# GpSimd's queue in the last sample, the first units of a convolution, and the turning of the first expert rows in another order

### Which function is being tuned?

```python
theta, phi, g = (xf @ W + b for W, b in ...)              # 32 features each
x = x + softmax(theta @ phi.T) @ g @ W_out + b_out         # per sample, 1024 x 1024
t = x as tokens
q, k, v = split(ln(t) @ w_qkv.T)                           # 8 heads of 32
k1 = softmax(q @ k_l.T); k2 = softmax(q_l @ k_l.T); k3 = softmax(q_l @ k.T)
t = t + (k1 @ (pinv(k2) @ (k3 @ v))) @ w_out.T + b_out
xf = ln(t)                                                 # all 4096 tokens
probs = softmax(xf @ W_gate); top 2 of 16 with their gates
y = t + sum over experts e: gate_e * (gelu(xf @ W1[e]) @ W2[e])
```

### What was edited?

GpSimd: the last two writes of cells of a sample's routing come at the end of the next sample's head pass, and no longer between the first spreads of inverses; the first two expert gathers are issued two tiles earlier and together, ahead of that step's deviation, and the third and the fourth where the first two were. The table that they need (token_of) is made one step earlier on VectorE. TensorE turns the first two blocks of rows ahead of the last tiles' steps and no longer behind them, and VectorE copies them there; ScalarE's Gelu (with its table) comes before the copy of the last unit, and both first expert weights are staged ahead of the copy of the last sample's rows. In the convolutions of samples 1 to 3, TensorE turns the upper half of the normed rows before the first unit, in place of one of three rounds of filler transposes, and the gate before the third unit's scores; VectorE copies g before the second maximum and the logits before the fifth.

```diff
@@ -473,6 +473,8 @@
                     write_cells(i - 1, 2 * (s - 1))
                     pool.wait_ge(t_act, i * UNITS + NT + s + 1)
                     write_cells(i - 1, 2 * (s - 1) + 1)
+                for n in range(2 * NT - 2, 2 * NT):
+                    write_cells(i - 1, n)
 
             def gather_cells(k, landed):
 
@@ -520,24 +522,24 @@
                 for t in range(NT + 3):
                     if t < NT:
                         spread_inverses(t)
-                    if i >= 1 and t < 2:
-                        write_cells(i - 1, 2 * NT - 2 + t)
                     if i == B - 1 and t == 2:
                         pool.wait_ge(starts_made, 1)
                         pool.wait_ge(cells_written, 16 * 2 * EARLY)
                         gather_cells(0, early_cells_in)
+                    if i == B - 1 and t == NT - 3:
+
+                        pool.wait_ge(tokens_ready, 1)
+                        pool.wait_ge(gates_stored, 16)
+                        pool.wait_ge(xn2_stored, 16 * 3 * (B - 1))
+                        pool.wait_ge(q_mm, B * 4)
+                        for n in range(2):
+                            gather(n)
                     if t >= 3:
                         pool.wait_ge(x2_done, i * NT + t - 3 + 1)
                         apart(pool, "pool")
                         deviation(t - 3, i).then_inc(dev2_ready, 1)
-                    if i == B - 1 and t == NT - 2:
-
-                        pool.wait_ge(tokens_ready, 1)
-                        pool.wait_ge(gates_stored, 16)
-                        pool.wait_ge(xn2_stored, 16 * 3 * (B - 1))
-                        pool.wait_ge(q_mm, B * 4)
-                    if i == B - 1 and NT - 2 <= t < NT + 2:
-                        gather(t - (NT - 2))
+                    if i == B - 1 and NT - 2 <= t < NT:
+                        gather(t - (NT - 2) + 2)
                 pool_steps.close()
 
             def gather_ahead(n):
@@ -994,23 +996,22 @@
                 if i >= 1:
                     turn_g(i)
                     bulk_done(19, i - 1)
-                    awake(2, 3)
+                    awake(2, 2)
+                    turn_high(i - 1)
                 for s in range(NT + 2):
                     for k in range(2):
                         if s < NT:
                             turn_probs(s, k)
+                    if s == 2 and i >= 1:
+                        gate_turned(i - 1)
                     for k in range(2):
                         if s + 2 < NT:
                             scores(s + 2, k)
-                    if s == 0 and i >= 1:
-                        turn_high(i - 1)
                     if s == 1:
                         pe.wait_ge(g_ready, i + 1)
                         if i >= 1:
 
                             bulk_done(23, i - 1)
-                    if s == 2 and i >= 1:
-                        gate_turned(i - 1)
                     if s == NT:
                         awake(5, 2)
                     if 1 <= s <= NT:
@@ -1179,14 +1180,18 @@
                         queries(3)
                     if s == 4 and i == B - 1:
                         early_turned()
+                    more = i + 1 < B
+                    if s == NT and not more:
+                        turn_rows(1, 0, 7)
                     if 1 <= s <= NT:
                         values(2 * NT + s - 1)
+                    if s == NT - 1 and not more:
+                        turn_rows(0, 0, 6)
                     if 1 <= s < NT:
                         turn_inverses(s)
                     if s >= 2:
                         finish(2 * NT + s - 2)
 
-                    more = i + 1 < B
                     if s == NT - 2 and more:
                         pe.wait_ge(x_loaded, (i + 2) * 16)
                         turn(16, xs, 0)
@@ -1200,8 +1205,6 @@
                         turn_low(i)
                     if s == NT and not more:
                         turn_low(i)
-                        for n in range(2):
-                            turn_rows(n, 0, 6 + n)
 
             pe.wait_ge(tables_ready, 1)
 
@@ -1395,6 +1398,8 @@
                 for s in range(NT):
                     if s + 1 < NT:
                         exponentials(2 * NT + s + 1)
+                    elif i == B - 1:
+                        act.activation(warm[:], zero_col[:], ACT.Gelu)
                     turned(2 * NT + s)
                     if s == NT - 2 and i + 1 < B:
                         bulk(17, x0T[:, 1, 0:512])
@@ -1425,11 +1430,10 @@
                 if ahead(i, u, 2):
                     stage_w1(n + 2, p, True)
 
-            act.activation(warm[:], zero_col[:], ACT.Gelu)
             act.wait_ge(tables_ready, 1)
-            stage_w1(0, 0, False)
+            for n in range(2):
+                stage_w1(n, n, False)
             bulk(19, xT[:, 1, 0:512], j=B - 1)
-            stage_w1(1, 1, False)
 
             def late_gates_out():
 
@@ -1783,19 +1787,21 @@
                         either(i)
                         counted(i)
 
+                if i >= 1:
+                    g_out(i)
                 maxima(1)
                 if i == 0:
                     for n in range(2, 4):
                         prepared(n)
-                g_out(i)
+                    g_out(i)
                 dve.wait_ge(xb_ready, i + 1)
                 for s in range(NT + 2):
-                    if s + 2 < NT:
-                        maxima(s + 2)
                     if s == 0 and i >= 1:
                         bulk(22, xT[:, 0, 512:1024], j=i - 1)
                     if s == 2 and i >= 1:
                         logits_out(i - 1)
+                    if s + 2 < NT:
+                        maxima(s + 2)
                     if s == 1 and i >= 1:
                         gate_out(i - 1)
                     if s >= 2:
@@ -1914,10 +1920,10 @@
                     dve.tensor_scalar(slot_i[:, sure], PS[:, 1, D:D + SURE], -1.0, None, ALU.add)
                     dve.tensor_copy(expert_row[0:1, 0, :], PS[0:1, 1, D + P:D + P + BW]).then_inc(cells_read, 1)
                     dve.wait_ge(cells_read, 1)
+                    dve.tensor_scalar(token_of[:, sure], slot_i[:, sure], 1, None, ALU.logical_shift_right).then_inc(tokens_ready, 1)
 
                 def early_tables():
 
-                    dve.tensor_scalar(token_of[:, sure], slot_i[:, sure], 1, None, ALU.logical_shift_right).then_inc(tokens_ready, 1)
                     dve.tensor_scalar(row_of[:, sure], slot_i[:, sure], 1, None, ALU.logical_shift_right)
                     dve.tensor_copy(expert_of[0:1, sure], expert_row[0:1, 0, sure])
                     for u in range(2):
@@ -1976,6 +1982,8 @@
                         if more:
                             bulk(20, x0T[:, 0, 512:1024])
                         out_t(2 * NT + s - 1)
+                        if not more:
+                            rows_turned(1, 1, 1, 7)
                     if s >= 3:
                         stats1(s - 3)
                     if 1 <= s and s + 2 < NT:
@@ -1993,12 +2001,11 @@
                         out_t(2 * NT + s - 1)
                     if 1 <= s < NT:
                         inverses_turned(s)
+                    if s == NT - 1 and not more:
+                        dve.wait_ge(tables_ready, 1)
+                        rows_turned(0, 0, 0, 6)
                 if more:
                     phi_out(i + 1, 0)
-                else:
-                    dve.wait_ge(tables_ready, 1)
-                    for n in range(2):
-                        rows_turned(n, n, n, 6 + n)
                 rows1(NT - 1)
                 if more:
                     phi_out(i + 1, 1)
```

### What did one profiled run look like?

One profiled execution on the slowest core, in us unless ns is written; L12 is line 12 of the kernel. 1 busy time (PEld: TensorE's weight loads), 2 busy tenths in 40 slices (PEclk: granted clock), 3 DMA queues, 4 the chain that ended last, 5 costly groups with the idle time before them and its releaser, 6 DMA issues.

```text
span 916.1 us, 21068 instructions
## 1 busy us (share of the span) xinstructions
PE 875.3 (96%) x6717; PEld 681.3 (74%) x6718; DVE 529.8 (58%) x1545; ACT 448.4 (49%) x1061; POOL 367.3 (40%) x457
## 2 busy tenths in 40 slices
PE   7999999999999999999999999799999999999993
PEld 5566777566777566777666776599999999899983
DVE  4677767787767687767777885645542222222221
ACT  3725376625368544358563338635444444444440
POOL 3340003161223152322131222436867665666664
PEclk9999999999999999999999999989999999999997
DMA  4100001300000300000232008394445343434330
GB/s 127 48 1 2 1 2 35 105 1 2 1 1 26 115 2 1 1 2 1 87 100 92 1 2 233 119 318 100 75 70 79 62 69 58 62 60 63 58 52 4
DMA packets 49772, 51.24 MB, mean 56 GB/s; under 512 B 12832, under 2 KB 42912, under 8 KB 49696
## 3 DMA queue, kind: packets, MB, share of 16 engines
q0 software_dynamic: 16768, 19.01, 13.1%
q1 hardware_dynamic: 30608, 31.11, 10.9%
q10 hardware_dynamic: 2320, 0.14, 0.2%
HBM read 33.13 MB, written 19.06 MB: 57 GB/s over the span
## 4 chain that ended last, share of the span: by engine, by line
PE 75%; DMA 9%; DVE 5%; issue 4%; POOL 3%; SPq 1%; ACT 1%; ACTq 0%; POOLq 0%; DVEq 0%
PE PS L729 13%; PE PS L1218 10%; PE PS L1229 9%; PE PS L1112 8%; PE PS L766 7%; DMA out_dram<-low,row_of 5%; PE PS L917 4%; PE PS L839 3%; PE PS L845 3%; PE PS L834 3%; PE PS L938 3%; PE PS L1037 3%; DMA low<-rows_scratch,token_of 2%; PE PS L933 2%; POOL out_dram L566 2%
## 5 line engine op out<-in xcount | busy, mean ns | idle before, releaser
L1218 PE MATMUL PS<-low 128*128 128x128 f32 x1264 | 155.6, 277 | 0.0
L1486 DVE TENSOR_REDUCE neg_max<-PS 128x1 f32<-128x1024 f32 (+1 forms) x96 | 117.3, 1222 | 62.7 <-PE PS L845 21.8
L2125 DVE TENSOR_SCALAR low<-PS,slot_gate 128x256 f32<-128x256 f32 x79 | 38.2, 484 | 197.2 <-PE PS L1229 131.2
L1229 PE MATMUL PS<-arena,low 128*128 x632 | 149.3, 380 | 0.0
L1218 PEld LDWEIGHTS PS<-low 128*128 128x128 f32 x1264 | 149.2, 194 | 0.2
L1346 ACT COPY arena<-PS 128x1024 f32<-128x1024 f32 x96 | 98.2, 1023 | 83.0 <-PE PS L729 82.9
L729 PE MATMUL PS<-ident,arena 128*128 128x128 f32 x1008 | 133.1, 276 | 5.3 <-ACT arena L1346 3.6
L729 PEld LDWEIGHTS PS<-ident,arena 128*128 128x128 f32 x1008 | 115.4, 144 | 25.7 <-issue 16.3
L1424 ACT ACTIVATE low<-PS 128x512 f32<-128x512 f32 x79 | 47.2, 597 | 157.8 <-PE PS L1218 157.7
L1229 PEld LDWEIGHTS PS<-arena,low 128*128 128x128 f32 x632 | 114.3, 191 | 12.2
L1333 ACT ACTIVATE arena<-PS,neg_max 128x1024 f32<-128x1024 f32 x64 | 71.6, 1119 | 63.6 <-DVE neg_max L1486 63.5
(11 more groups left out here) (280 smaller groups left out, 1366.1 us busy)
## 6 DMA issues: line engine op xcount, KB each, us to landing
arena<-in_L_ffn_W_dram SPq DMA_DIRECT2D x32, 512.0 KB, 8.1
out_dram<-t SPq DMA_DIRECT2D x4, 1024.0 KB, 9.4
arena<-in_x_dram SPq DMA_DIRECT2D x3, 1024.0 KB, 6.5
rows_scratch<-arena SPq DMA_DIRECT2D x4, 512.0 KB, 3.8
rows_scratch<-arena SPq DMA_DIRECT2D x8, 256.0 KB, 2.7
low<-rows_scratch,token_of POOLq DMA_INDIRECT x79, 2.9
out_dram<-low,row_of POOLq DMA_INDIRECT x79
arena<-in_x_dram SPq DMA_DIRECT2D x2, 512.0 KB, 4.9
```

Of the source, the lines that this page charges most:

```text
L1218: mm = pe.matmul(PS[:, 2 + p, hc * P:(hc + 1) * P], w1_now[:, p, c * H + hc * P:c * H + (hc + 1) * P], xgT[:, p, c, :], start=c == 0, stop ...
L1229: mm = pe.matmul(PS[:, 6 + p, 0:D], hT[:, p, c, :], w2_sb[:, bass.ds(e * (HC * D) + c * D, D)], start=c == 0, stop=c == HC - 1)
L1486: dve.tensor_reduce(dst, src, AX.X, ALU.max, negate=True).then_inc(s_max, 1)
```

### What were the times without the change?

| | |
|---|---|
| median of 3 runs | 918.74 us (914.8 to 920.31) |
| profiled execution | 917.86 us, span 916.1 us |
| TensorE matmul busy | 875.3 us (96%) |
| TensorE weight load busy | 681.3 us (74%) |
| VectorE busy | 529.8 us (58%) |
| ScalarE busy | 448.4 us (49%) |
| GpSimd busy | 367.3 us (40%) |

### What was predicted before the run?

Where the change acts, TensorE was taken to set the pace, standing still at three kinds of place. Gains of 5.9 + 1 + 2.5 = 9.4 us, off a kernel taken at 918.74 us, gave 909.5 us, between 904 and 915.5.

### Did it help?

Faster: a run takes 0.83% less time than it did.

| | before | after |
|---|---|---|
| median of 7 runs | 914.8 us (912.92 to 920.31) | 908.58 us (906.93 to 909.29) |
| profiled execution | 917.86 us, span 916.1 us | 908.69 us, span 906.9 us |

The ratio of after to before is 0.9917, with a 95% interval of 0.9891 to 0.9944: 0.8% faster, 7.6 us by the ratio, 6.2 us between the medians. The three runs before that were known at first (median 918.74 us) lay 4 us above the median of all seven. The two profiled executions differ by 9.2 us; that of before (917.86 us) lay in the middle of those first three runs, not near their lower end, and 3 us above the median of all seven. Which stage is shorter in a run at that median, no trace shows.

What follows compares the result with a forecast made beforehand.

Steps and rivals of the forecast that it cites:

- The gathers and the clock: Between attention and experts: gathers issued before the weight stream remove TensorE's gap and clock fall, 0.7 + 2.9 + 1.4 + 0.85, about 5.9 us.
- The cell writes: Last sample's spreads of inverses: writes moved ahead spare most of the 1.5 us wait, 1 us.
- The convolutions: Three convolutions: earlier gate turn saves 2.3 us, normed rows turned during the first exponential 1.2 us; 2.5 of 3.5 counted.
- some of these gains will be taken up by the next wait, so I count 2.5 of the 3.5 us: Three convolutions: following waits absorb part of the savings, so only 2.5 of 3.5 us is counted.
- The expert stage behind it keeps TensorE busy, so the gain should reach the end: Experts, behind the entry: TensorE stays busy there, so the entry's gain of about 5.9 us should reach the kernel's end.
- The feared slower case: Last token tiles held up by row turns before gathers land, plus 0.4 us per convolution from the copy: about 922 us.

### Why was the prediction nearly right, and where it was not?

The measured time, 908.58 us, lies close to the forecast 909.5, but partly by luck, because two errors met. The kernel before was taken at 918.74 us and has a median of 914.8 over seven runs; the gain was put at 9.4 us and is 6.2 between the medians, 7.6 (5.1 to 10.0) by the ratio. It fell into the outcome "within 1%", which had a chance of 0.47 against 0.49 for more.

**The main cause.** The three sources of the gain were the ones named, worth 10.6 us together: 5.4 us at the entry into the experts, where the first two gathers now land before TensorE needs their rows, 3.7 us in the convolutions, 1.6 us at the spread of inverses. In the trace 2.4 us of it is lost again in the expert stage (1.45 us in a second profile), where the first scatters of expert rows come further forward in the weight stream. The two profiles, 9.2 us apart, account for these sizes; that the medians lie only 6.2 us apart stays open, as no run of the kernel before near its median was traced.

- **The gathers and the clock: right, 0.5 us too large.** The prediction put 5.9 us on TensorE's standstill between attention and experts, because a gather that takes 7.09 us amid the weight stream kept TensorE waiting for 3.6 us and then cost it its clock. The way from the cell table's transposes to the first hidden layer went from 22.77 to 17.40 us, 5.4 us. With only the gathers moved ahead it is 17.85 us, and the second gather lands in 2.8 us. With the kernel before left in its order and the stream taken away from the gathers, it is 18.20 us, the second gather lands in 2.9 us, and the first hidden layer runs at full clock. So the gathers' landing made the gap, and the place of the row turns on TensorE, with the copies and ScalarE's order, gives 0.4 us. On contention the Trainium skill, "DMA: Bandwidth & Descriptors", section "Queues, rings and completion order", says that each DMA engine goes round between the queues that it has work for; the trace agrees as far as it goes, with 7.09 us for a gather beside a full stream (335 GB/s) and 2.9 us in the median. On the clock, "TensorE: Matmul & The Clock Gate" of the Trainium skill, section "What's actually happening", has two states, 1.2 GHz when idle and 2.4 GHz when busy; by that the first hidden layer, at 3.20 us before and 1.79 us when the second one ran, should fall to the second's time once the gap is gone, and it did.
- **The cell writes: undersized.** Moved out of the last sample's spreads of inverses, they were to save 1 us, and 1.6 us came: the read of the cell table waited 4.57 us for the cell writes before and 0.21 us after. This move was not run alone; every profile that has it shows the gain and no other does.
- **The convolutions: the terms were right, the discount was wrong.** The step that failed is "some of these gains will be taken up by the next wait, so I count 2.5 of the 3.5 us". The new order of three convolutions was to save 2.3 us of waits for the logits' marker and 1.2 us by the earlier turn of the normed rows. The three waits of 0.77 us vanished, and 1.4 us more came with the earlier turn and the filler round left out, which were not run apart: 3.7 us in the traces, the whole 3.5 us and a little more. Put into the kernel before alone, the new order of the convolutions made it 4.7 us (2.8 to 6.5) faster.
- **"The expert stage behind it keeps TensorE busy, so the gain should reach the end": wrong.** This is the step that cost the most. The first four scatters go in turn, each behind the landing of the one before, and the gathers stand behind them in GpSimd's queue. That was so before, too: the fourth scatter started 18.4 us after the first, but the gathers were far enough ahead for TensorE to wait for none until 780 us. After, the first scatter starts 13.5 us behind the first of the late weight loads and no longer 19.1 us, the first four take 23.6 us, and TensorE waits 0.23, 1.18 and 0.81 us for gathers between 617 and 628 us: 2.2 of the 2.4 us lost. With the late loads spaced out behind the scatters these came 4.7 us apart, and no such wait was left. That kernel ran 3.6 us faster (904.3 and 907.89 us); of the 4.3 us between the two profiles, 2.5 us lie up to TensorE's end, the rest is a quicker run of the last scatters, whose cause was not tested. With the whole end of the last sample put into the kernel before, 5.3 us were gained at the entry and 2.0 us (0.4 to 3.7) at the end; its trace does not show where the rest went.
- **The feared slower case did not come.** It had VectorE and TensorE stop at the earlier row turns before the gathers had landed. The turns at 580.19 and 581.85 us had no wait.

### What carries over to other kernels?

When work is moved ahead, ask what the transfers behind it will meet at the earlier time: the first gathers gained by overtaking the weight stream, and the first scatters lost by being pushed further into it. A load that is needed only much later can be spaced out behind the transfers that are waited for; here the kernel with its loads spaced out was 3.6 us faster, beside 7.4 us for the whole change on the same chip, though only 2.5 of the 4.3 us between the profiles can be laid to that. To put all these loads off behind one wait was no way to do it: that made the kernel before 14 us slower. Where a profile names what ended a wait, look whether that had long been done: the copy that the second scatter needed had ended 3.8 us earlier, and what it waited for was a landing. And a gap of a few microseconds on TensorE is to be priced with the slower clock behind it, which the rows show as the same instruction at two durations.

### What was not expected?

VectorE stands still at one place in the second sample's head pass, before the same copy, for a time that changes from execution to execution. VectorE's timelines of the kernel before, of the one with the early gathers alone and of the changed kernel's second profile:

```profile
244.06 0.42 DVE L1890 COPY arena<-PS 128x256 f32<-128x256 f32 x1 [2.02 <-PE PS L1112]
```

```profile
245.60 0.42 DVE L1892 COPY arena<-PS 128x256 f32<-128x256 f32 x1 [3.69 <-remote]
```

```profile
241.05 0.42 DVE L1896 COPY arena<-PS 128x256 f32<-128x256 f32 x1 [0.80 <-PE PS L1113]
```

At its longest TensorE waits 2.4 us for it and runs at a lower clock afterwards (0.93 in the mean from 225 to 274 us), and the stage takes 70.00 instead of 64.63 us. The four kernels that were profiled in one series, none with the whole change, lost 1.9 to 5.4 us there, and the kernel before was some 4 us slower in that series than in the two others (918.89 us against 914.8 and 915.3), so the stop may explain most of the scatter of these times. A packet of 8 KB of an instruction queue lands 0.6 to 3.5 us before VectorE goes on in each of the eight traces. The Trainium skill, "Runtime: NRT & Kernel Launch", section "Instruction fetch mechanics", has the refills of the engines' instructions mostly hidden; if this stop is one, here it was not. That it is one was not shown, nor whether the change has any part in its being short in all three profiles of the changed order.
